# Four chained image layers on eight cores: depthwise taps folded into matmuls, a norm with one trip over the partitions, shifted planes built in PSUM, the gather table in pieces

## The chip, the cores and the metric

The kernel runs on the 8 cores of one Trainium2 chip. Every core works on one image of the batch of eight and the cores exchange nothing. The time is device microseconds of the slowest core. An engine is named as the profile names it: PE is TensorE (matmuls), PEld its weight loads, DVE is VectorE, ACT is ScalarE, POOL is GpSimd, SP is SyncE, which here only issues DMAs.

## The reference

Four layers follow each other on an image x of 128 channels and 32 by 32 pixels (N = 1024), all in float32.

```python
# L0: linear attention, two 3x3 convolutions, gate
wv = (vsum[:, :, None] + qkv) * denom[:, None, :]
attn = rw @ wv + rb
x = conv3x3(conv3x3(attn, c1) + c1b, c2) * x + x          # + c2b inside
# L1: three dilated depthwise-separable convolutions to 16 channels, softmax attention over 1024 positions
x = x + co(softmax(Fp2^T Fp3) applied to Fp1)
# L2: norm over the whole image, 2x2 mean, two 1x1 maps, depthwise 3x3, SiLU, scans
mu = mean(x, (C, H, W)); var = var(x, (C, H, W))
y = (x - mu) * rsqrt(var + 1e-5) * gn_w + gn_b
y = y.reshape(B, C, 16, 2, 16, 2).mean(axis=(3, 5))
y = einsum('oc,bchw->bohw', w_in, y); y, gate = y[:, :64], y[:, 64:]
y = silu(depthwise3x3(y, w_dw))
y = 0.5 * (scan_rows(y) + scan_cols(y)) * sigmoid(gate)   # delta = sigmoid(wd y + bd), value = wv y + bv
x = x + resize_bilinear(w_out @ y, 32, 32)
# L3: squeeze to 32 channels, deformable 3x3 convolution, expand
h = relu(bn1(w1 @ x))
off = conv3x3(h, woff) + boff                             # 18 offsets and 9 masks for each pixel
samp = bilinear(h, pixel + tap + off) * sigmoid(mask)     # 9 taps
out = relu(bn3(w3 @ relu(bn2(conv(samp, w2)))) + x)
```

## The kernel before

The kernel is written engine by engine: one function for each of SP, POOL, PE, ACT and DVE, each a fixed order of instructions, with semaphores `S[...]` counted up by producers and waited on by consumers. Nothing schedules anything: what stands earlier in an engine's function runs earlier on that engine, and a wait holds back all that stands behind it there. The whole image of a core lies in SBUF (128 channels on the partitions, 1024 pixels in the free dimension); most steps run in two halves of 512 pixels, one PSUM bank each (`bank(i)`).

The change lies in L2 and L3, which begin when `x2` (the output of L1) is written, half by half.

**L2.** DVE takes `bn_stats` of both halves of `x2` and aggregates them per channel (L891). A matmul with a matrix of 1/128 (`mean`) brings the mean over the channels to every partition (L501); DVE forms each channel's variance around that mean (L894 to L897); a second matmul averages these (L503); DVE, one square root on ACT (L673) and DVE again turn the result into a scale and a shift, which L909 applies to the pooled image, giving `y0` (128 by 256). POOL meanwhile pools `x2` and builds `w2d`, a block matrix for L3. One matmul with `winY` (L507, the 64 channels twice) and one with `winG` (L508, the gate) follow. ACT copies the first into a padded tile `ypad` (L678, and L679, which turns rows into columns for the second 64 partitions). Nine DVE steps then do the depthwise convolution, one tap each (L915, L918). A sigmoid on ACT (L683) and a product on DVE (L920) give `y2`; two matmuls `wd` and `wv` (L516, L517) feed the scans along rows (first 64 partitions) and columns (last 64). The sum of the scans times the gate (L936, L937) goes through `wout` (L522), ACT scales it to `zp` (L690), and DVE resizes it into `x3` in four steps (L943 to L952).

PE has little to do here, and `running(b, n)` (L464) puts n matmuls on it whose result nobody reads. They stand in PE's order like any others.

**L3.** The squeeze `w1` is a sum of two matmuls per half: one on `x2` early (L511), one on `x3` at the end (L528). Its weights stand four times side by side, so that the 32 channels come out on four groups of 32 partitions. `S4` holds four copies of the squeezed image with a border of one pixel, each shifted by 0 or 1 in y and x. ACT (L701) and DVE (L963, L971) write it in eight pieces of 32 partitions, each with scale, bias and ReLU of the batch norm. When all eight are there, `offsets(0)` (L533) makes the first half's offsets, then nine transposes (L553) turn `S4` into `quads`, whose rows hold the four corners that a bilinear sample needs. ACT and DVE copy them out of PSUM (L709, L973), and SP writes them as one DMA of 576 KB to a table in HBM (L232). `offset_columns` (L541) turns the offsets, and some twenty small DVE steps (L981 to L1011) make row numbers `ix` and weights `wq`. POOL then issues 72 indirect DMAs (9 taps, 8 tiles of 128 pixels; L283), each of which gathers 128 rows of 512 bytes. DVE weighs and sums what lands (L1018, L1021, L1024) in parts of four tiles, the last tap in parts of 4, 2 and 2 tiles; PE adds up the taps (L564), and a short tail follows.

POOL starts the gathers after these two waits:

```python
pool.wait_ge(S["table_in"], 16)
pool.wait_ge(S["ix"], a // HT + 1)
```

## Time and profile before

| | us |
|---|---|
| median of 3 runs | 246.88 |
| lowest and highest | 244.54, 247.55 |
| the profiled execution | 246.05 |
| its slowest core (0), first to last instruction | 244.2 |
| what lies around the span (launch and end) | 1.85 |
| spans of the other cores | 238.4 to 242.5 |

The printed page is that of core 7 (span 240.6 us); the views quoted below are those of core 0, the slowest, unless they say otherwise. A row of a timeline gives start, length, engine, line, operation, output and input, shape, and in brackets the idle time before it with what ended it. A matmul of float32 counts as two records.

### The profile page before, as it was taken

To read this page: it belongs to the slowest core of one execution; us is meant where nothing else is said; L and a number is where in the kernel's file an instruction comes from. 1 tells how busy PE (TensorE), PEld (TensorE's weight loads), DVE (VectorE), ACT (ScalarE), POOL (GpSimd) and SP (SyncE) were. 2 spreads that over 40 slices of the span, in tenths; PEclk is the share of its full clock that TensorE was granted. 3 is DMA by queue.
4 is the path that set the end of the run, shared out by engine and by line. 5 is a ranking of instruction groups with operands and counts; after the bars stand their busy time and mean duration, and the time that the engine had idled before them with its cause. 6 is when DMAs were issued, how large, how long until landed. Compare 5 with 4: busy or idle time off the path is not lost.

```text
span 240.6 us, 1648 instructions; the slowest of 8 cores (238.4 to 244.2 us)
## 1 busy us (share of the span) xinstructions
PE 130.3 (54%) x541; PEld 83.9 (35%) x541; DVE 112.3 (47%) x238; ACT 55.1 (23%) x112; POOL 82.1 (34%) x100
## 2 busy tenths in 40 slices
PE   0499879999999899987977710102012021020230
PEld 0597757777653534555654410000000000000010
DVE  0574590132587941073759573335433453345432
ACT  2485130201657345534014410000000000000002
POOL 9100000000000000035004047777777777777700
PEclk9999979999999957997799975555555555555555
DMA  6910000000000000000000032211111211111102
GB/s 193 283 64 0 3 1 0 0 3 1 0 0 0 0 0 3 0 0 0 0 3 0 30 80 55 56 55 55 55 55 55 55 55 55 55 55 55 55 11 87
DMA packets 4488, 9.18 MB, mean 38 GB/s; under 512 B 1280, under 2 KB 2432, under 8 KB 4352
## 3 DMA queue, kind: packets, MB, share of 16 engines
q0 software_dynamic: 2304, 4.72, 6.8%
q10 hardware_dynamic: 576, 2.39, 3.1%
q1 hardware_dynamic: 1600, 1.97, 3.1%
q8 instruction: 4, 0.07, 0.1%
q14 instruction: 4, 0.03, 0.1%
HBM read 7.96 MB, written 1.11 MB: 38 GB/s over the span
## 4 chain that ended last, share of the span: by engine, by line
PE 40%; DVE 22%; issue 18%; POOL 9%; DMA 5%; ACT 4%; DVEq 0%; SPq 0%
PE psum L365 12%; POOL G L283 9%; DVE kvt L1021 6%; PE psum L293 4%; DVE G L1018 4%; PE psum L392 4%; DMA wa<-in_first 3%; PE psum L436 2%; DVE mx L852 2%; PE psum L444 2%; PE psum L403 2%; DMA quad_table<-work 2%; PE psum L299 2%; DVE E L1024 1%; PE psum L464 1%
## 5 line engine op out<-in xcount | busy, mean ns | idle before, releaser
L283 POOL DMA_INDIRECT G<-quad_table,ix x72 | 68.1, 946 | 29.3 <-issue 19.2
L564 PE MATMUL psum<-E,w2d 128*128 128x256 f32 x16 | 9.7, 712 | 74.6 <-issue 74.6
L1018 DVE TENSOR_TENSOR G<-G,psum 128x512 f32<-128x512 f32 (+1 forms) x19 | 12.5, 660 | 50.4 <-DMA G<-quad_table,ix 50.4
L259 POOL TENSOR_TENSOR work<-x 128x256 f32<-128x256 f32 x2 | 1.4, 716 | 99.3 <-DVE x L885 99.3
L564 PEld LDWEIGHTS psum<-E,w2d 128*128 128x128 f32 x16 | 4.0, 312 | 79.7 <-issue 79.7
L365 PE MATMUL psum<-attn,c 128*128 128x512 f32 x108 | 28.3, 426 | 3.1 <-ACT c L619 2.7
L365 PEld LDWEIGHTS psum<-attn,c 128*128 128x128 f32 x108 | 21.5, 200 | 9.4 <-issue 3.4
L718 ACT ACTIVATE kvt<-psum,bnb,bns 128x256 f32<-128x256 f32 x1 | 0.6, 565 | 92.6 <-PE psum L564 92.6
L464 PE MATMUL psum<-xs,identr 128*128 128x512 f32 x60 | 18.6, 432 | 0.6 <-DVE work L929 0.6
L1021 DVE TENSOR_REDUCE kvt<-G 128x128 f32<-128x512 f32 (+1 forms) x19 | 18.5, 973 | 0.6
L464 PEld LDWEIGHTS psum<-xs,identr 128*128 128x128 f32 x60 | 11.5, 196 | 4.6 <-DVE work L929 1.0
L852 DVE TENSOR_REDUCE mx<-psum 128x1 f32<-128x1024 f32 x8 | 9.5, 1220 | 2.1 <-PE psum L415 2.1
L293 PE MATMUL psum<-wkvq,xs 128*128 128x256 f32 x24 | 5.5, 421 | 9.0 <-DVE xs L731 9.0
L392 PE MATMUL psum<-x1p,wf 128*96 128x512 f32 x36 | 9.1, 411 | 0.0
L436 PE MATMUL psum<-f 96*128 96x512 f32 x16 | 7.9, 554 | 1.2 <-DVE f L864 0.9
L275 POOL TENSOR_TENSOR res<-x 128x512 f32<-128x512 f32 x2 | 2.6, 1292 | 17.1 <-DVE x L952 17.1
L293 PEld LDWEIGHTS psum<-wkvq,xs 128*128 128x128 f32 x24 | 5.2, 328 | 9.0 <-DVE wkvq L731 9.0
L840 DVE COPY Y<-psum 32x512 f32<-32x512 f32 (+3 forms) x9 | 5.9, 654 | 2.3 <-PE psum L392 2.0
L392 PEld LDWEIGHTS psum<-x1p,wf 128*96 128x96 f32 x36 | 5.9, 164 | 3.0
L803 DVE SCALAR_TENSOR_TENSOR attn<-psum,wt,attn 128x512 fp32r<-128x512 f32 x2 | 1.4, 749 | 11.5 <-ACT attn L626 11.5
L436 PEld LDWEIGHTS psum<-f 96*128 96x128 f32 x16 | 3.7, 246 | 8.0 <-issue 3.3
L415 PE MATMUL psum<-f 96*128 96x512 f32 x16 | 6.1, 479 | 0.5 <-DVE mx L852 0.5
(218 smaller groups left out, 225.1 us busy)
## 6 DMA issues: line engine op xcount, KB each, us to landing
G<-quad_table,ix POOLq DMA_INDIRECT x72
wt<-in_rest ACTq DMA_DIRECT2D x1, 1120.0 KB, 12.6
G<-in_convs SPq DMA_DIRECT2D x1, 576.0 KB, 11.7
G<-in_convs ACTq DMA_DIRECT2D x1, 576.0 KB, 13.5
quad_table<-work SPq DMA_DIRECT2D x1, 576.0 KB, 4.3
xin<-in_x SPq DMA_DIRECT2D x1, 512.0 KB, 5.9
wa<-in_first ACTq DMA_DIRECT2D x1, 385.0 KB, 6.3
out_x<-res SPq DMA_DIRECT2D x1, 256.0 KB
```

Of the source, the lines that this page charges most:

```text
L283: pool.indirect_dma_start(G[:, k, t, :], None, table, bass.IndirectOffsetOnAxis(ap=ix[:, TAPS * t + k:TAPS * t + k + 1], axis=0)).then_inc ...
L293: m = mm(out, lhsT(i), rhs(j), start=start and n == 0, stop=stop and n == 2)
L365: m = mm(bank(banks[h]), cw[:, i, tap * C:(tap + 1) * C], attn[:, j, dy + HR * h:dy + HR * h + HR, dx:dx + W], start=n == 0, stop=n == 26)
L392: m = mm(bank(3 * h + n)[0:96, :], wf[:, i, dx].rearrange("p y r -> p (y r)"), x1p[:, part, image_rows(h), c0:c0 + W], start=dx == 0 and p ...
L415: m = mm(bank(b + h), f2[:, 128 * t:128 * (t + 1)], half_of(f3, h), start=True, stop=True)
L436: mm(softmax_bank(9 * g + 1 + j), f3[:, 128 * j:128 * (j + 1)], half_of(f2, g), start=True, stop=True)\
L464: mm(bank(b), identr[:], half_of(xs[:, 0, :], 0), start=True, stop=True)
L564: mm(bank(2)[:, 0:T * CB], w2d[:, k, :], flipped[k], start=k == 0, stop=k == TAPS - 1).then_inc(S["conv_ps"], 1)
L840: v.tensor_copy(Y[s, i, to, :], image(bank(3 * h + n)[s, :], W)[:, fr, :]).then_inc(S["Yv"], 1)
L852: v.tensor_reduce(mx[:, t:t + 1], bank(b, 2), AX_X, ALU.max).then_inc(S["mx"], 1)
L1018: v.tensor_tensor(four, four, wq[:, a:b, k, :].unsqueeze(3).to_broadcast([128, b - a, 4, CB]), ALU.mult).then_inc(S["gw"], 1)
L1021: v.tensor_reduce(part.rearrange("p (t c) -> p t c", c=CB), four.rearrange("p t g c -> p t c g"), AX_X, ALU.add)\
```

## The change

Six things are done at once.

- **Taps folded.** POOL multiplies `winY` with the nine taps early in the kernel (`wy`, nine matrices of 128 by 128 in a free part of `G`, written after the weights have landed). `y0` is written into a zero-padded tile `y0p`, and nine matmuls, each with its own weights and a shifted view of `y0p`, add up the depthwise convolution in bank 4 (`y1`). `ypad`, its two ACT copies and the nine DVE steps go. The sigmoid reads PSUM. The column half of `wd` and `wv` reads `y2` transposed, in tiles of 64 by 64.
- **Norm in one trip.** The mean of the first half (`mv0`) is brought to all partitions early (`pivot`); the deviation from it and its square go through `mean` in one matmul of two columns.
- **Planes shifted in PSUM.** The scale of bn1 goes into the weights (`w1f`), its bias into a matmul of one row (`b1row` with `inside`, which is 1 inside the border and 0 on it). The four shifted copies are built in PSUM in three chunks of rows (15, 10, 9), with tiles of 32 output partitions. ACT and DVE then write `S4` with one ReLU per chunk, border included. The transposes that prepare `w1f` and `b1row` stand in L1.
- **Offsets ahead of table blocks.** The nine table tiles go in three pieces (3, 4, 2) with a DMA each, and `offsets(0)` stands after the first piece's transposes.
- **Small steps.** `base` is lowered by a half, so that the rounding takes one step, and the copy `offT` goes.
- **Last tap in four parts** of 4, 2, 1 and 1 tiles.

The weight block `in_rest` grows from 1120 KB by nine times 64 columns for the taps, less some others: 2743 columns in place of 2240. The number and places of the `running` matmuls change.

On PE, between the last matmul of L1 and `wd`, there stands before (`mv` and `gs` are the norm's columns, `work` holds `y0` and `y2`, L464 are the `running` matmuls):

```order
L299 MATMUL psum<-wt,rcol 128x128 x4
L464 MATMUL psum<-xs,identr 128x512 x8
L501 MATMUL psum<-mv,mean 128x1
L503 MATMUL psum<-gs,mean 128x1
L464 MATMUL psum<-xs,identr 128x512 x4
L507 MATMUL psum<-work,wt 128x256
L508 MATMUL psum<-work,wt 128x256
L511 MATMUL psum<-x,wt 128x512 x2
L464 MATMUL psum<-xs,identr 128x512 x12
L516 MATMUL psum<-work,wt 128x256
L517 MATMUL psum<-work,wt 128x256
```

In the same place there stands now (`G` is where the folded taps `wy` lie, L515 are the bias rows, L521 the squeeze in four tiles of 32, L500 the `running` matmuls):

```order
L563 MATMUL psum<-mv,mean 128x1
L515 MATMUL psum<-inside,b1row 32x510 x4
L521 MATMUL psum<-x,w1f 32x14x32 x2
L521 MATMUL psum<-x,w1f 32x15x32 x2
L500 MATMUL psum<-xs,identr 128x512 x2
L569 MATMUL psum<-gs,mean 128x2
L500 MATMUL psum<-xs,identr 128x512 x6
L574 MATMUL psum<-y0p,G 128x256 x9
L576 MATMUL psum<-y0p,wt 128x256
L500 MATMUL psum<-xs,identr 128x512 x3
L581 MATMUL psum<-work,wt 64x256
L582 MATMUL psum<-work,wt 64x256
```

The nine tap matmuls stand where `winY` stood, the first chunk of the squeeze has moved ahead of the norm's second matmul, and the other two chunks stand behind `wd` and `wv`.

On PE, from `wout` to the last offsets, there stands before:

```order
L522 MATMUL psum<-work,wt 128x256
L464 MATMUL psum<-xs,identr 128x512 x8
L528 MATMUL psum<-x,wt 128x512 x2
L464 MATMUL psum<-xs,identr 128x512 x8
L533 MATMUL psum<-S,wt 32x512 x4
L553 MATMUL psum<-wt,S 128x128 x9
L541 MATMUL psum<-wt,xin 128x27 x4
L533 MATMUL psum<-S,wt 32x512 x4
L541 MATMUL psum<-wt,xin 128x27 x4
```

And now:

```order
L590 MATMUL psum<-work,wt 128x256
L500 MATMUL psum<-xs,identr 128x512 x8
L521 MATMUL psum<-x,w1f 32x14x32 x2
L521 MATMUL psum<-x,w1f 32x15x32 x2
L521 MATMUL psum<-x,w1f 32x10x32 x4
L521 MATMUL psum<-x,w1f 32x8x32 x2
L521 MATMUL psum<-x,w1f 32x7x32 x2
L600 MATMUL psum<-wt,S 128x128 x3
L607 MATMUL psum<-S,wt 32x512 x4
L600 MATMUL psum<-wt,S 128x128 x6
L615 MATMUL psum<-wt,xin 128x27 x4
L607 MATMUL psum<-S,wt 32x512 x4
```

The squeeze on `x3` comes in three chunks, the eight `running` matmuls between squeeze and offsets are gone, and the nine transposes are split around `offsets(0)`.

The diff, cut to what the text speaks of:

```diff
@@ sync
-            sp.wait_ge(S["quads_a"], 2)
-            sp.wait_ge(S["quads_v"], 1)
-            sp.dma_start(table.rearrange("(t p) c -> p t c", p=QP), quads).then_inc(S["table_in"], 16)
+            tiles = table.rearrange("(t p) c -> p t c", p=QP)
+            for n, (a, b) in enumerate(PIECES):
+                if n == 1:
+                    sp.wait_ge(S["quads_v"], 1)
+                else:
+                    sp.wait_ge(S["quads_a"], n // 2 + 1)
+                sp.dma_start(tiles[:, a:b, :], quads[:, a:b, :]).then_inc(S["table_in"], 16)
@@ gpsimd
+            pool.wait_ge(S["wt_in"], 16)
+            dwr = w("dwr").rearrange("p (k o) -> p k o", k=TAPS)
+            for i in range(2):
+                g.tensor_tensor(wy[:, :, INNER * i:INNER * i + INNER], w("winY").unsqueeze(1).to_broadcast([128, TAPS, INNER]), dwr,
+                                ALU.mult).then_inc(S["wy"], 1)
...
-            pool.wait_ge(S["table_in"], 16)
             for n, (k, a, b) in enumerate(parts):
                 if k == 0:
                     pool.wait_ge(S["ix"], a // HT + 1)
+                if n == 0:
+                    pool.wait_ge(S["table_in"], 16 * 3)
@@ tensor
+            def plane(c, g, inner):
+                dy, dx = divmod(g, 2)
+                r0, r1 = CHUNKS[c]
+                if not inner:
+                    return bank(1 + c)[32 * g:32 * g + 32, 0:(r1 - r0) * QS], inside[0:1, r0 + dy:r1 + dy, dx:dx + QS]
+                lo, hi = max(r0, 1 - dy), min(r1, H + 1 - dy)
+                out = image(bank(1 + c)[32 * g:32 * g + 32, 0:(r1 - r0) * QS], QS)
+                return out[:, lo - r0:hi - r0, 1 - dx:W + 1 - dx], slice(lo - 1 + dy, hi - 1 + dy)
+            def biases(c):
+                for g in range(4):
+                    out, ones_in = plane(c, g, False)
+                    mm(out, b1row[0:1, 32 * g:32 * g + 32], ones_in, start=True, stop=False)
+            def squeezed(c, img, stop):
+                for g in range(4):
+                    out, rows = plane(c, g, True)
+                    m = mm(out, w1f[:, 32 * g:32 * g + 32], img[:, rows, :], start=False, stop=stop)
+                return m
...
+            for tap in range(TAPS):
+                m = mm(y1, wy[:, tap, :], y0p[:, tap // 3:tap // 3 + h2, tap % 3:tap % 3 + w2], start=tap == 0, stop=tap == TAPS - 1)
+            m.then_inc(S["y1"], 1)
+            mm(bank(5)[:, 0:NP], w("winG"), y0, start=True, stop=True).then_inc(S["gate_ps"], 1)
+            running(6, 3)
             pe.wait_ge(S["y2"], 1)
+            for b, name in ((6, "wd"), (7, "wv")):
+                mm(bank(b)[rows, 0:NP], w(name)[rows, rows], y2[rows], start=True, stop=True)
+                mm(bank(b)[cols, 0:NP], w(name)[cols, cols], image(y2[cols], w2).rearrange("p a b -> p b a"),
+                   start=True, stop=True).then_inc(S["dv_ps"], 1)
...
+            pe.wait_ge(S["s4a"], 1)
+            quad_tiles(0)
+            pe.wait_ge(S["s4v"], 1)
             offsets(0)
+            pe.wait_ge(S["s4a"], 2)
+            quad_tiles(1)
+            quad_tiles(2)
             offset_columns(0)
             offsets(1)
             offset_columns(1)
@@ scalar
+            act.wait_ge(S["y1"], 1)
+            a_(es, y1, ACT.Sigmoid).then_inc(S["es"], 1)
+            act.wait_ge(S["gate_ps"], 1)
             a_(gate, bank(5)[:, 0:NP], ACT.Sigmoid).then_inc(S["gate"], 1)
...
+            for c in (0, 2):
+                act.wait_ge(S["w1_ps"], c + 1)
+                r0, r1 = CHUNKS[c]
+                a_(S4f[:, QS * r0:QS * r1], bank(1 + c)[:, 0:(r1 - r0) * QS], ACT.Relu).then_inc(S["s4a"], 1)
+            act.wait_ge(S["tab_ps"], 1)
+            a_(quad_rows(0), quad_bank(0), ACT.Copy).then_inc(S["quads_a"], 1)
+            act.wait_ge(S["off4_ps"], 1)
+            a_(half_of(off4, 0), bank(4), ACT.Identity, bias=vec("boff")).then_inc(S["off4"], 1)
+            act.wait_ge(S["tab_ps"], 3)
+            a_(quad_rows(2), quad_bank(2), ACT.Copy).then_inc(S["quads_a"], 1)
```

## Rows read from the trace of the kernel before

**Rows 1.** The cores: span and mean granted TensorE clock, the slowest.
```profile
core 0: 244.2 us, clock 0.745
```

**Rows 2.** Line L283, the gathers: ns min/median/max, first and last start.
```profile
L283 POOL DMA_INDIRECT G<-quad_table,ix x72: 940/944/1128, 142.7 to 231.5; - x72
```

**Rows 3.** The chain that ended last, 106 to 146 us: start, length, what.
```profile
106.85 1.17 PE psum L299 x8
...
110.22 0.22 DVE mv L891
...
110.58 0.37 PE psum L501 x2
...
113.36 0.54 DVE work L909
...
113.94 1.22 PE psum L507 x2
115.16 0.85 PE psum L508 x2
...
119.43 3.01 PE psum L464 x12
122.44 0.45 PE psum L516 x2
...
122.91 0.48 ACT work L685
...
126.09 0.42 DVE work L936
...
126.54 0.59 DVE work L937
...
136.04 1.07 PE psum L533 x8
137.10 1.03 PE psum L553 x8
...
138.94 3.43 DMA quad_table<-work
...
142.65 1.13 POOL G L283
```

**Rows 4.** Timeline of DVE, the taps, the resize and the first row numbers.
```profile
116.47 4.13 DVE L918 SCALAR_TENSOR_TENSOR work<-ypad,wt,work 128x256 f32<-128x256 f32 x8
121.08 0.42 DVE L920 TENSOR_TENSOR work<-work 128x256 f32<-128x256 f32 x1 [0.49 <-ACT work L683]
...
129.59 2.50 DVE L952 SCALAR_TENSOR_TENSOR x<-work 128x256 f32<-128x256 f32 x4
...
140.91 0.24 DVE L999 TENSOR_SCALAR ix<-ixf,wt 128x36 uint32<-128x36 f32 x1
```

**Rows 5.** Timeline of PE, the turned offsets of the first half.
```profile
138.07 0.97 PE L541 MATMUL psum<-wt,xin 128*128 128x27 f32 x8
```

**Rows 6.** Windows: us, busy PE, PEld, DVE, ACT, POOL (records), clock, DMA share, GB/s.
```profile
113.00:114.00 1.00, 0.06 (x1) 0.06 (x1) 0.85 (x3) 0.82 (x2) 0.68 (x2) 0.50 0.00 0
...
119.00:120.00 1.00, 1.00 (x4) 0.64 (x3) 0.93 (x3) 0.00 (x0) 0.00 (x0) 0.61 0.00 0
```

**Rows 7.** Line L952, the resize: ns min/median/max, first and last start.
```profile
L952 DVE SCALAR_TENSOR_TENSOR x<-work x4: 416/422/1487, 129.6 to 130.6; 128x256 f32<-128x256 f32 x4
```

**Rows 8.** Timeline of POOL at the same time.
```profile
130.50 1.31 POOL L275 TENSOR_TENSOR res<-x 128x512 f32<-128x512 f32 x1 [16.76 <-DVE x L952]
```

**Rows 9.** Timeline of DVE early in L0, the second scaling of the keys.
```profile
16.68 0.69 DVE L748 TENSOR_TENSOR kvt<-kvt,krn 128x512 f32<-128x512 f32 x1
```

**Rows 10.** DMA issues, core 0: engine, size, us from issue to landing.
```profile
wt<-in_rest ACTq DMA_DIRECT2D x1, 1120.0 KB, 13.5
```

**Rows 11.** The chain of waits at the end, from the last gather's landing.
```profile
234.16 0.43 DVE G L1018
...
234.62 0.60 DVE kvt L1021
```

More of the change, by code:

```diff
@@ L154, in build @@
         S4 = sb("S4", [128, H + 2, W + 2])
-        offT = sb("offT", [128, T, 27])
+        S4f = S4[:].rearrange("p a b -> p (a b)")
+        w1s = sb("w1s", [128, C])
+        w1f = sb("w1f", [128, C])
+        b1row = sb("b1row", [1, C])
+        inside = sb("inside", [1, H + 3, W + 3])
         quads = work[0:QP, 0:QT * 128].rearrange("p (t c) -> p t c", t=QT)
@@ L507, in _ @@
-            mm(bank(4)[:, 0:NP], w("winY"), y0, start=True, stop=True).then_inc(S["yw_ps"], 1)
-            mm(bank(5)[:, 0:NP], w("winG"), y0, start=True, stop=True).then_inc(S["yw_ps"], 1)
-            for h in range(2):
-                mm(bank(1 + h), w("w1T"), half_of(x2[:].rearrange("p a b -> p (a b)"), h), start=True, stop=False)
-            for tap in range(TAPS - 1):
-                pe.wait_ge(S["y1"], tap + 1)
-                running(3, 2 - tap % 2)
-            pe.wait_ge(S["y2"], 1)
@@ L521, in _ @@
+            running(4, 6)
             pe.wait_ge(S["yg"], 2)
             mm(bank(0)[:, 0:NP], w("wout"), yg, start=True, stop=True).then_inc(S["z2_ps"], 1)
-            running(3, 8)
-            for h in range(2):
-                pe.wait_ge(S["rs"], 2 * h + 2)
-                mm(bank(1 + h), w("w1T"), half_of(x3[:].rearrange("p a b -> p (a b)"), h), start=False, stop=True)\
-                    .then_inc(S["w1_ps"], 1)
+            running(4, 8)
+            for c in range(3):
+                pe.wait_ge(S["rs"], 4 if c else 2)
+                squeezed(c, x3, True).then_inc(S["w1_ps"], 1)
@@ L530, in offsets, with quad_tiles @@
+            def quad_tiles(n):
+                for t in range(*PIECES[n]):
+                    m = nc.tensor.transpose(bank(5 + n)[0:QP, (t - PIECES[n][0]) * 128:(t - PIECES[n][0] + 1) * 128],
+                                            S4f[:, QP * t:QP * (t + 1)], w("ident"))
+                m.then_inc(S["tab_ps"], 1)
             def offsets(h):
@@ L649, in _ @@
             a_(spare[:, 1:2], ones[:, 0:1], ACT.Exp)
+            act.wait_ge(S["w1c_ps"], 2)
+            a_(w1f[:], bank(0)[:, 0:128], ACT.Copy).then_inc(S["w1c"], 1)
+            a_(b1row[:], bank(0)[0:1, 128:256], ACT.Copy).then_inc(S["w1c"], 1)
             act.wait_ge(S["f1T_ps"], 1)
@@ L690, in _ @@
                 a_(zp[:, :, dst], z[:, :, src], ACT.Copy, scale=1.0 / 64).then_inc(S["zp"], 1)
-            act.wait_ge(S["zeroed"], 13)
-            act.wait_ge(S["consts"], 19)
-            for h in range(2):
-                act.wait_ge(S["w1_ps"], h + 1)
-                for grp in range(ACT_SHIFTS[h]):
-                    dy, dx = divmod(grp, 2)
-                    s = slice(32 * grp, 32 * grp + 32)
-                    y = 1 - dy + HR * h
-                    a_(S4[s, y:y + HR, 1 - dx:W + 1 - dx], image(bank(1 + h)[s, :], W), ACT.Relu, scale=bns[s, 0:1],
-                       bias=bnb[s, 0:1]).then_inc(S["s4a"], 1)
@@ L711, in _ @@
-            act.wait_ge(S["off4_ps"], 2)
-            a_(half_of(off4, 1), bank(4), ACT.Identity, bias=vec("boff")).then_inc(S["off4"], 1)
-            for h in range(2):
-                act.wait_ge(S["offT"], h + 1)
-                a_(em[:, HT * h:HT * h + HT, :], offT[:, HT * h:HT * h + HT, 18:27], ACT.Sigmoid).then_inc(S["em"], 1)
+            for c in (0, 2):
+                act.wait_ge(S["w1_ps"], c + 1)
+                r0, r1 = CHUNKS[c]
+                a_(S4f[:, QS * r0:QS * r1], bank(1 + c)[:, 0:(r1 - r0) * QS], ACT.Relu).then_inc(S["s4a"], 1)
@@ new lines, in _ @@
+            act.wait_ge(S["tab_ps"], 1)
[4 more added lines that the diff above has]
+            a_(quad_rows(2), quad_bank(2), ACT.Copy).then_inc(S["quads_a"], 1)
+            act.wait_ge(S["off4_ps"], 2)
+            a_(half_of(off4, 1), bank(3), ACT.Identity, bias=vec("boff")).then_inc(S["off4"], 1)
@@ L717, in _ @@
+            for h in range(2):
+                act.wait_ge(S["ixs"], 7 * h + 1)
+                a_(em[:, HT * h:HT * h + HT, :], turned(h)[:, :, 18:27], ACT.Sigmoid).then_inc(S["em"], 1)
+            act.wait_ge(S["consts"], 19)
             act.wait_ge(S["conv_ps"], TAPS)
@@ L919, in _ @@
+            v.tensor_scalar(y0, image(p2, w2), gs[:, 11:12], gs[:, 5:6], ALU.mult, ALU.add).then_inc(S["y0"], 1)
             dve.wait_ge(S["es"], 1)
```

208 lines of the change are left out of this document (97 added, 111 removed).

## The prediction, made before the changed kernel ran

> **What bounds the kernel now.** I read the cores first: core 0 ends last [rows 1], and its 244.2 us of span stand in the 246.05 us of the profiled execution, which is 0.83 us under the median of 246.88. Then the line of the gathers: 72 indirect DMAs start between 142.7 and 231.5 us, so one every (231.5 - 142.7) / 71 = 1.25 us, of which 0.94 is POOL at work [rows 2]. That one rate fills the last 102 us but for a short tail, and the change does not touch it. What ends earlier before 142.65 ends the kernel earlier by as much. Then the chain of waits from the end of L1's statistics to the first gather, and in it who is late where. The norm takes 113.90 - 110.22 = 3.68 us, with two trips to PE and one to ACT [rows 3]. From `y0` to `wd` the chain names PE: `winY` and `winG` take 1.22 and 0.85 us where a matmul of the same 256 columns takes 0.45 later (`wd`) [rows 3]. The windows tell why: TensorE's granted clock is 0.50, its level of 1.2 GHz, from 113 us to about 119.8 (0.61 in the last window is a half for 0.78 us and full for the rest), and in the first of these windows PE is busy for 0.06 us: it had run out of work around the norm [rows 6]. Beside it the nine DVE taps run to 120.6 and `y2` to 121.50 [rows 4]; `wd` starts only at 122.44, behind `running` matmuls that PE worked off at half clock. From the end of `x3` at 132.09 [rows 4] to the first gather at 142.65 it is one chain without slack: planes, offsets, transposes, copy, DMA [rows 3].
>
> **The norm.** Removed from the chain: one trip to PE, 0.37 and its hops (110.44 to 110.97, 0.5), and two small steps of DVE, at L891's 0.22 each. Added: a copy of the pivot, 0.22. Gain 0.7, between 0.3 and 0.9 [rows 3]. It holds only if PE is free in time. L1's last matmuls (L299) end at 108.02; the norm's matmul is due four small DVE steps after 110.22, at about 111.1. In between PE now runs pivot (0.37), four bias rows (1.07, as four tiles of 32 outputs took in L533), the first squeeze (1.07) and two `running` (at most 0.25 each, as the twelve in a row show): 3.0 us into 3.1 [rows 3]. There is no slack: what these cost beyond that delays the norm one for one.
>
> **Taps as matmuls.** Nine matmuls at full clock are 9 x 0.45 = 4.05 (the row of `wd`, which also had to load its own weights), 0.15 to drain, 0.48 for the sigmoid out of PSUM (L685), 0.43 for `y2` (L920), 0.12 of hops: 5.2 from `y0` to `wd`. PE itself has `winG` and three `running` behind the taps and is free at 4.05 + 0.45 + 0.75 = 5.25, so no later. Before, it was 122.44 - 113.90 = 8.5. Gain 3.3. The clock is the choice here: I take full, since PE now has work for all but about 0.5 of the 5 us before the taps, where the last microsecond held 0.06 before. The half is a rival below.
>
> **The column half read transposed.** No row shows PE reading with such a step. DVE took 0.59 for the same transposed read that costs 0.42 straight (L937 against L936) [rows 3]; by that ratio `wd` costs 0.2 more, and I take that, between 0 and 0.45 (twice). By the Trainium skill (SBUF — State Buffer, Door 1: The DMA port swizzle) consecutive reads inside one 16-byte line are free and each step to a new line pays; every step here is 64 bytes. Without a penalty the sum would be 0.2 better, with the doubling 0.25 worse.
>
> **Chunks 1 and 2 behind `wd` and `wv`.** Twice four tiles of 340 and 320 and twice of 306 and at most 256 columns: 1222 of 512 columns at 1.07 are 2.55 us; six `running` at most 1.5; `wd` and `wv` 0.9. Together 4.95 at most, against 127.13 - 122.44 = 4.7 until `yg` [rows 3]. Hidden, with nothing to spare: I take 0, between 0 and 0.3. A change of tile shape shows no gap: L533 ends at 137.11 and L553, with another shape, starts at 137.10 [rows 3].
>
> **The table.** Counted from the end of `x3`. Before: 3.95 us of planes (to 136.04), 1.07 offsets, 1.03 transposes, 0.8 copy, 3.43 DMA, 0.28 to POOL: 10.56 [rows 3, 4]. Now: two chunks of squeeze (1.2), in whose shadow ACT writes the first; the second and third chunk's ReLU (0.55) beside three transposes (0.35); offsets from 1.7 to 2.75; four transposes to 3.2, DVE copies them out by 3.95; two more transposes and ACT's copy, behind its 0.7 on the offsets, by 4.0. SP issues at 3.95 and 4.35. The last two pieces are 384 of 576 KB. With 3.43 for 576 KB they land 2.3 us after the first of the two issues if all of that is bytes, and 3.43 if none is; I take 2.9, so 6.9, and the gather at 7.2. The row numbers come next: offsets at 2.75, ACT 0.7, columns 1.0 from 3.5 [rows 5], then DVE, which took 2.1 from the last column (139.04) to the row numbers (141.15), less 0.45 for the two steps that go [rows 4, 5]: 6.2, hidden by 0.7. Gain 10.55 - 7.2 = 3.35, between 2.8 and 3.9.
>
> **The tail.** Behind the last gather DVE multiplied and summed 256 columns in 0.43 + 0.60 [rows 11] and turned the result. Half the columns save at most half, some 0.6 with the turn; fixed parts stay. I take 0.4, between 0.1 and 0.6.
>
> **What is added early.** POOL builds `wy` when the weights have landed, 13.5 us after an issue in the first two microseconds [rows 10], and perhaps 1 us later for 22% more bytes: at about 15 to 16 us. PE first waits for them behind the products with `m2`, well after the keys' scaling at 16.68 [rows 9], so the bytes themselves cost nothing. But `wy` is two POOL products of 576 columns, by L275's 1.31 for 512 [rows 8] about 1.45 each, and they meet DVE. L952 shows what that can do: three of its steps took 0.42, and the one that began at 130.6, just after POOL's add had begun at 130.50, took 1.49, to the end of that add [rows 7, 8]. Both read two operands from SBUF. The second scaling of the keys does too, at the time when `wy` is built, and PE waits for it. The cost is 0 if they miss each other, 1.4 if it waits out a whole product; I take 0.7. The transposes for `w1f` in L1 stand where PE waits for DVE's row maxima: nothing.
>
> **The sum.** 0.7 + 3.3 - 0.2 + 3.35 + 0.4 - 0.7 = 6.85. From the profiled execution 246.05 - 6.85 = 239.2, from the median 240.0; I forecast **239.6**. With the terms' bounds its own range is 237.8 to 241.6.
>
> **Rivals.**
>
> *The clock falls before the taps.* For it: it did in this place before [rows 6], and the bias rows use one row of the array, of which no row of this trace tells what it does for the clock. Against it: the gaps are filled. Half the clock for 6.8 us costs at most 3.4 us, and less where it falls late or rises early; I take 2.0: 241.6, up to 243.0.
>
> *The clock falls in the table stage.* The eight `running` before the offsets are gone, and PE waits for DVE and ACT up to the last squeeze. Some 4.4 us of PE work lie on the chain there; at half clock for part of it 1 to 3.4, I take 2.2: 241.8.
>
> *The bias tiles do not share the array.* The four tiles of one L533 group overlap (four matmuls of 512 columns in 1.07, one alone is 2 x 0.45) [rows 3], but those read all 128 rows; a tile of one row is not shown. One after another the first four cost 4 x 0.9 = 3.6 in place of 1.07, all of it ahead of the norm, and the others 4.5 in place of 1.35, ahead of `wout`: 5.7 worse, 245.3. Should PE, doing this, also fall to half clock, the extra doubles to 11.4, and the kernel is slower than before: 251.0. It turns from gain to loss where the twelve bias matmuls cost 6.85 more than I count. The Trainium skill (TensorE: Matmul & The Clock Gate, Part 3: Packing small matmuls — row/col tiling) says that a weight load overlaps running matmuls only where the row group differs, and these four share theirs; by that rule it would be this case, but L533's tiles share theirs too, and the trace speaks against it.
>
> **How the numbers follow.** Forecast 0.62; clock before the taps 0.15; clock in the table stage 0.12; bias tiles in a row 0.07 at full clock (245.3) and 0.04 at half (251.0, up to 254 with the taps at half too). Two per cent, about what a measurement of this kernel can tell from no change, is 241.9 and 251.8. Faster by more: 0.62 x 0.97 + 0.15 x 0.6 + 0.12 x 0.5 = 0.75; slower by more 0.03; the rest 0.22. The range from 237.2 to 243.2 leaves out the bias tiles and the ends of the others, some 0.17.
>
> **What would show it.** In the changed kernel's trace the clock stays at 1.00 from L1's end through the taps, the taps end 4.2 us after `y0`, and `wd` starts 5.2 after it. The bias rows take about 1.1 for four. The first gather starts some 7.2 us after the last step of `x3`, behind the third table piece and not behind the row numbers. L748's second row is longer than 0.69, with POOL's product beside it. The gathers keep their 1.25 us. I am wrong if the first gather on core 0 starts later than about 138 us, and the two stages say which term it was.

## The result, and the profile after

The changed kernel takes 243.03 us (median of 4 runs, 242.78 to 243.79) and the kernel before, on the same chip, 247.22 (244.54 to 247.88). The ratio is 0.985, with an interval of 0.981 to 0.990. Ratios and intervals leave out executions in which one die ran longer at a lower clock or which lay over 1.5% above the fastest; medians are of all executions. 4.2 us are won where 6.85 were forecast, and 0.985 stands against a forecast ratio of 0.971 (239.6 to 246.88): a gain clear of noise, but under two per cent. 243.03 lies 0.2 us inside the stated range, and outside the one that the terms' bounds give.

The cores of the profiled execution (242.80 us), span and mean granted clock:

```profile
core 0: 237.8 us, clock 0.770
...
core 4: 239.2 us, clock 0.749
```

Core 4 is now the last. The stages of the slowest core of each kernel (core 0 before, core 4 after; each length is the difference of two rows of a timeline), and beside them what the mean of all eight cores won. "Statistics" is the start of L1's last `bn_stats`:

| stage | before | after | won | won, mean of 8 | forecast |
|---|---|---|---|---|---|
| first instruction to the end of the split of x | 10.72 | 8.86 | 1.86 | -0.08 | - |
| from there to L1's last statistics | 98.77 | 99.98 | -1.21 | -1.44 | -0.7 |
| statistics to `y0` (the norm) | 4.40 | 3.92 | 0.48 | 0.46 | 0.7 |
| `y0` to `dl` (taps, `wd`) | 9.02 | 6.37 | 2.65 | 2.69 | 3.3 - 0.2 |
| `dl` to `yg` (scans) | 4.21 | 4.21 | 0 | -0.02 | 0 |
| `yg` to `zp` (`wout`) | 0.79 | 2.79 | -2.00 | -1.37 | 0 |
| `zp` to `x3` | 4.18 | 4.19 | 0 | -0.01 | 0 |
| `x3` to the first gather | 10.56 | 7.62 | 2.94 | 3.52 | 3.35 |
| first gather to the last output row | 97.82 | 97.53 | 0.29 | 0.25 | 0.4 |

The sum is 5.0 on the slowest cores, as the spans say (244.2 less 239.2), and 4.0 on the mean (241.0 less 237.0). The first line is no work of the change: the weights land at different times on different cores in both kernels, core 0 before was the last of its eight and core 4 after the first, and the 1.86 us are luck. Around the span lie 3.6 us in this execution and 1.8 in the others of the same kernel, so 5.0 of span are 3.25 between the two profiled executions. From the last statistics to `x3` the lengths agree within 0.03 us on all cores wherever no fall of the clock lies in them; the causes below are read from such lengths, core by core, rather than from the time of the slowest of eight.

**The taps.** Timeline of core 0 of the changed kernel, statistics to `dl` (start, length, engine, line, output and input, and the idle time before):

```profile
106.02 1.06 PE L515 MATMUL psum<-inside,b1row 1*32 1x510 f32 x8
107.01 1.01 PE L521 MATMUL psum<-x,w1f 128*32 128x448 f32 x8
...
109.04 0.38 PE L569 MATMUL psum<-gs,mean 128*128 128x2 f32 x2 [0.35 <-DVE gs L967]
...
110.89 0.51 DVE L982 TENSOR_SCALAR y0p<-work,gs 128x256 f32<-128x256 f32 x1
111.45 4.15 PE L574 MATMUL psum<-y0p,G 128*128 128x256 f32 x18 [0.53 <-DVE y0p L982]
115.64 0.38 ACT L750 ACTIVATE work<-psum 128x256 f32<-128x256 f32 x1 [3.92 <-PE psum L574]
...
116.06 0.42 DVE L985 TENSOR_TENSOR work<-psum,work 128x256 f32<-128x256 f32 x1 [4.66 <-ACT work L750]
116.67 0.43 PE L581 MATMUL psum<-work,wt 64*64 64x256 f32 x1
...
117.12 0.60 PE L582 MATMUL psum<-work,wt 64*64 64x256 f32 x1
...
117.76 0.47 ACT L754 ACTIVATE work<-psum,wt 128x256 f32<-128x256 f32 x1 [1.30 <-PE psum L582]
```

The bias rows (L515) overlap as [rows 3] let expect: four matmuls of one row in 1.06 us. PE waits for DVE ahead of the norm's matmul, not DVE for the bias rows. The nine taps take 4.15 us and `wd` starts 5.27 behind `y0`. But `dl` starts 1.09 behind `wd`, where it was 0.47 in the chain before [rows 3], or 0.63 counted as here from the start of the product's own row (L516, 122.28 to 122.91), which overlaps the matmul ahead of it. Of the four products the two that read the column half (L582) take 0.60 for a pass that costs L581 0.38.

**`wout`.** The same timeline of core 0, further on:

```profile
118.52 0.77 PE L515 MATMUL psum<-inside,b1row 1*32 1x340 f32 x8
119.22 0.75 PE L521 MATMUL psum<-x,w1f 128*32 128x320 f32 x8
119.90 0.72 PE L515 MATMUL psum<-inside,b1row 1*32 1x306 f32 x8
120.54 0.63 PE L521 MATMUL psum<-x,w1f 128*32 128x256 f32 x8
121.10 2.69 PE L500 MATMUL psum<-xs,identr 128*128 128x512 f32 x6
121.39 0.60 DVE L1002 TENSOR_TENSOR work<-work 64x256 f32<-64x256 f32 x1
...
123.59 1.06 PE L590 MATMUL psum<-work,wt 128*128 128x256 f32 x2
...
124.68 0.55 ACT L759 ACTIVATE work<-psum 128x256 f32<-128x256 f32 x3 [6.45 <-PE psum L590]
```

`yg` is written at 121.99, and `wout` (L590) stands behind six filling matmuls until 123.59. The windows of core 0 show why these take 2.69 us (columns as in [rows 6]):

```profile
120.00:121.00 1.00, 1.00 (x16) 0.20 (x15) 0.93 (x3) 0.00 (x0) 0.00 (x0) 1.00 0.00 0
121.00:122.00 1.00, 1.00 (x7) 0.74 (x4) 0.96 (x2) 0.00 (x0) 0.00 (x0) 0.70 0.00 0
122.00:123.00 1.00, 1.00 (x4) 0.80 (x3) 0.00 (x0) 0.00 (x0) 0.00 (x0) 0.50 0.00 0
```

The granted clock falls to 0.50, the 1.2 GHz level, with PE busy all the time (no gap between its records from `wd` on), behind products of one row and of 32 columns. On cores 3, 5 and 7 it stays at 1.00; there `yg` to `zp` is 1.24 us, and core 3 shows the queue without the clock:

```profile
123.87 1.66 PE L500 MATMUL psum<-xs,identr 128*128 128x512 f32 x6
124.16 0.60 DVE L1002 TENSOR_TENSOR work<-work 64x256 f32<-64x256 f32 x1
...
125.37 0.59 PE L590 MATMUL psum<-work,wt 128*128 128x256 f32 x2
```

So the queue alone costs 1.24 - 0.79 = 0.45 us, and on the five other cores the clock 1.4 to 1.6 more. Five is not fixed: three more profiled executions below have the same order from the taps to `wout` (the folded taps late, table and tail, the changed kernel again), and in them the clock falls here on four, three and two of eight cores. On all 14 of 32 cores it falls 4.36 to 4.78 us behind the start of `wd`, without a gap in PE's records.

**Early.** POOL's two products for the folded taps and DVE's two scalings of the keys, core 0 of the changed kernel:

```profile
15.62 3.24 POOL L287 TENSOR_TENSOR G<-wt 128x576 f32<-128x576 f32 x2 [7.51 <-DMA wt<-in_rest]
15.65 1.94 DVE L810 TENSOR_TENSOR kvt<-kvt,krn 128x512 f32<-128x512 f32 x1
17.70 1.70 DVE L810 TENSOR_TENSOR kvt<-kvt,krn 128x512 f32<-128x512 f32 x1
```

The two products apart, ns shortest/median/longest and first and last start, in the view of that tile:

```profile
L287 POOL TENSOR_TENSOR G<-wt x2: 1422/1639/1856, 15.6 to 17.0; 128x576 f32<-128x576 f32 x2
```

The scalings took 0.69 each before, on all cores [rows 9]. Six cores have both stretched (1.67 to 1.94), cores 4 and 6, where the first scaling began 0.4 and 0.8 us ahead of POOL, only the second (1.61, 1.44). PE waits for both.

**The table.** Core 0 from the last step of `x3`:

```profile
126.37 2.51 DVE L1017 SCALAR_TENSOR_TENSOR x<-work 128x256 f32<-128x256 f32 x4
...
135.01 0.24 DVE L1047 TENSOR_SCALAR ix<-ixf,wt 128x36 uint32<-128x36 f32 x1
```

The row numbers are ready 6.37 us behind `x3` (forecast 6.2). The first gather waits for the table and starts at 7.62 (forecast 7.2). The chain that ended last on core 0, from the last table piece on:

```profile
133.33 2.34 DMA quad_table<-work
135.67 0.02 issue
135.69 0.02 POOLq L317
135.71 0.79 issue
136.50 1.16 POOL G L319
```

The table has landed 6.79 us behind `x3`, where 6.9 was forecast; what is late is POOL. In the chain of core 0 before, one row lies between the landing and the gather:

```profile
142.38 0.28 issue
```

From landing to gather it is 0.28 us on all eight cores before and 0.83 on all eight after, and 0.83 on all cores of every later run. Before, the gather itself held the wait for the table; now that wait is an instruction of its own (L317), since the change put it behind the wait for `ix`, and the gather follows it. That the order of the two waits costs the 0.55 us is argued: no run swaps them alone.

**The tail.** Timeline of core 4, the last part, now one tile:

```profile
229.49 0.29 DVE L1066 TENSOR_TENSOR G<-G,psum 128x128 f32<-128x128 f32 x1 [0.30 <-DMA G<-quad_table,ix]
229.81 0.37 DVE L1069 TENSOR_REDUCE kvt<-G 128x32 f32<-128x128 f32 x1
```

0.66 us in place of the 0.43 and 0.60 of [rows 11].

### The profile page after: what moved, and what is told of

Read it like the earlier page. It is cut to its first block, busy times and chain, and to the rows that moved or that the text cites. A ratio compares the mean times of both kernels' runs of the same rounds, so it can differ in the third digit from the quotient of the medians.

```text
span 237.2 us, 1767 instructions; the slowest of 8 cores (233.5 to 239.2 us)
## 1 busy us (share of the span) xinstructions
PE 130.9 (55%) x604; PEld 82.1 (35%) x604; DVE 107.3 (45%) x228; ACT 51.9 (22%) x109; POOL 86.4 (36%) x104
## 3 DMA queue, kind: packets, MB, share of 16 engines
q10 hardware_dynamic: 576, 2.65, 3.7%
## 4 chain that ended last, share of the span: by engine, by line
PE 41%; DVE 20%; issue 18%; POOL 11%; DMA 5%; ACT 4%; SPq 0%; DVEq 0%; ACTq 0%; POOLq 0%
PE psum L401 12%; POOL G L319 11%; DVE kvt L1069 5%; PE psum L428 4%; DVE G L1066 3%; PE psum L329 3%; DMA wa<-in_first 3%; PE psum L472 3%; DVE mx L918 2%; PE psum L480 2%; PE psum L439 2%; PE psum L335 2%; PE psum L574 2%; PE psum L500 2%; DMA G<-quad_table,ix 1%
## 5 line engine op out<-in xcount | busy, mean ns | idle before, releaser
L634 PE MATMUL psum<-E,Y 128*128 128x256 f32 x16 | 9.7, 711 | 73.0 <-issue 56.3
L1066 DVE TENSOR_TENSOR G<-G,psum 128x512 f32<-128x512 f32 (+2 forms) x20 | 12.7, 633 | 48.9 <-DMA G<-quad_table,ix 48.5
L634 PEld LDWEIGHTS psum<-E,Y 128*128 128x128 f32 x16 | 4.0, 312 | 78.1 <-issue 60.0
L1069 DVE TENSOR_REDUCE kvt<-G 128x128 f32<-128x512 f32 (+2 forms) x20 | 18.6, 932 | 0.7
L500 PE MATMUL psum<-xs,identr 128*128 128x512 f32 x36 | 12.9, 468 | 0.0
L500 PEld LDWEIGHTS psum<-xs,identr 128*128 128x128 f32 x36 | 7.6, 221 | 2.8 <-issue 1.4
```

What stands on the lines that cost most here:

```text
L500: mm(bank(b), identr[:], half_of(xs[:, 0, :], 0), start=True, stop=True)
L634: mm(bank(2)[:, 0:T * CB], w2d[:, k, :], flipped[k], start=k == 0, stop=k == TAPS - 1).then_inc(S["conv_ps"], 1)
L1066: v.tensor_tensor(four, four, wq[:, a:b, k, :].unsqueeze(3).to_broadcast([128, b - a, 4, CB]), ALU.mult).then_inc(S["gw"], 1)
L1069: v.tensor_reduce(part.rearrange("p (t c) -> p t c", c=CB), four.rearrange("p t g c -> p t c g"), AX_X, ALU.add)\
```

## The experiments

**Folded taps late.** POOL is held back by `pool.wait_ge(S["wl"], 3)` until DVE has split the convolutions' weights.

> The changed kernel with GpSimd's two products that build the folded taps moved behind VectorE's last weight split (a wait on wl at 3, some 33 us), so that they lie beside the convolutions. In the changed kernel's profile the two scalings of the keys take 0.69 us each where GpSimd is idle and 1.44 to 1.94 us beside the products, on cores 4 and 6 one of them, on the six others both. Theory 1 (the two engines hold each other up, and the keys are on the path): both rows are 0.69 again on all cores, the first convolution starts 2.0 us sooner on six cores and 0.9 sooner on two, and the time falls by 1.5 to 2.2 us from 243.0, to 240.8 to 241.5. Rival: the scalings are hidden by the matmuls that follow, or the time goes to a later wait for the taps or for VectorE beside the products: 242.5 to 243.5. A second rival: starting sooner moves the two falls of the clock, and the slowest core gains 1 us or nothing.

Measured: 241.95 us (median of 4), ratio 0.984 (0.978 to 0.991) to a kernel before of 245.67 on that chip; the changed kernel's own ratio was 0.985, so the time of the slowest core shows no gain. All sixteen scalings take 0.69 again; the timeline of core 0:

```profile
15.55 0.69 DVE L811 TENSOR_TENSOR kvt<-kvt,krn 128x512 f32<-128x512 f32 x1
16.36 0.69 DVE L811 TENSOR_TENSOR kvt<-kvt,krn 128x512 f32<-128x512 f32 x1
...
34.02 2.87 POOL L288 TENSOR_TENSOR G<-wt 128x576 f32<-128x576 f32 x2 [25.93 <-DVE c L794]
```

The two engines hold each other up: shown. Mean over cores, the stretch from the split of x to L1's statistics falls from 98.47 to 96.78 us, 1.7, of 1.84 that the stretched rows had too much. For the time the second rival is right: the slowest core of the profiled execution was one on which the clock fell both early and ahead of `wout`.

**No filling matmuls ahead of `wout`.**

```diff
-            running(4, 6)
             pe.wait_ge(S["yg"], 2)
```

> The changed kernel without the six filling matmuls between chunk 2 and wout (running(4, 6)); nothing else differs. In the changed kernel's profile wout starts 0.6 us behind yg's last product on cores 3, 5 and 7, whose granted clock stays at 1.00 there, and 1.6 to 1.9 us behind it on cores 0, 1, 2, 4 and 6, whose clock stands at 0.50 for some 3 us. Theory 1 (length of the queue): the chunks end some 0.8 us ahead of yg, so wout starts at once, yg to zp is 0.8 to 0.9 us on every core in place of 1.24 and 2.7, and the time falls by 1.5 to 1.9 us from the changed kernel's 243.0, to 241.1 to 241.5. Rival (the clock): what is queued is only part, the clock falls all the same in this stretch or in the one behind it, wout itself takes 1.06 in place of 0.59 us, or the matmuls behind x3 run at half clock; then 242 to 243.

Measured: 242.68 us, ratio 0.987 (0.980 to 0.995). `wout` starts at once, but `yg` to `zp` is 1.31 us on all eight cores, since the clock now falls on all eight and `wout` itself is slow (core 0):

```profile
121.18 1.22 PE L589 MATMUL psum<-work,wt 128*128 128x256 f32 x2 [0.85 <-DVE work L1001]
```

Both theories hold a part: the queue is gone, the clock's 0.5 us stays. 0.79 is reached nowhere.

**Chunks 1 and 2 behind `wout`.** The loop over `biases(c)` and `squeezed(c, x2, False)` takes the place of `running(4, 8)`.

> The changed kernel with chunks 1 and 2 (bias rows and first products) behind wout, in place of the eight filling matmuls there; the six ahead of wout stay. Theory 1 (length of the queue): TensorE has 1.7 us of work between the two products of the scan and wout, 3.4 us of time, so wout starts at yg's end, yg to zp is 0.8 us in place of 2.7, and the chunks (2.9 us at full clock in the changed kernel's profile) fit ahead of x3's first rows, some 3.6 us behind wout's start: 241.1 to 241.3. Rival (the clock): TensorE idles some 1.7 us ahead of wout, the clock falls to 0.50, wout takes 1.06 us and the chunks 5.8, so that x3's own products come 1 to 2 us late and what is won ahead of wout is lost behind it: 242 to 243.5. A third: the fall in the changed kernel came from the one-row and 32-column products being next to each other; then it falls here too, behind wout, and x3's own products run at half clock: 242.

Measured: 243.07 us, ratio 0.981 (0.970 to 0.992). `yg` to `zp` is 0.79 on seven cores, but `x3` to the first gather is 8.2 to 8.5 us on four and 10.7 on a fifth. These five are the ones on which the clock falls at `wout` or behind it; on the three others it is 7.63 to 7.80. The rivals are right that it falls here too, but which of them is not shown: the chunks stand here now, and PE is also idle for 1.84 us ahead of `wout`.

**Both late.**

> The chunks late and the folded taps late, both edits of the two runs ahead of this one. Theory 1: they lie in different stretches and add up: 243.0 less 1.9 less 2.0 is 239.1, within 238.6 to 239.6, and both kernels are beaten; that is the time that the prediction named, reached by putting right the two terms that it mis-sized. Rival: one of the two gains nothing because of the clock: 241.

Measured: 241.14 us, ratio 0.978 (0.972 to 0.985), 2 us short of the sum. `yg` to `zp` is 0.79 on all cores, and `x3` to the gather 8.1 to 9.7. The clock falls behind `wout` on all eight, and PE is again idle for 1.84 us ahead of it. The timeline of core 3, behind its `wout`, shows chunk products at half clock, and at the end of the last row `x3`'s own products with them:

```profile
122.33 1.25 PE L522 MATMUL psum<-x,w1f 128*32 128x320 f32 x8
...
124.69 4.48 PE L522 MATMUL psum<-x,w1f 128*32 128x256 f32 x32
```

**Whole matmuls in place of the one-row products.** In chunks 1 and 2 `running(4, 3)` stands for `biases(c)`.

> The changed kernel with the one-row bias products of chunks 1 and 2 left out (so the output is another one) and three whole filling matmuls in each one's place, 0.83 us for 0.77 and 0.72: the queue ahead of wout is as long as before, and only what TensorE does in it differs. Theory 1 (the one-row products bring the clock down): the granted clock stays at 1.00 from the taps to x3 on all cores and yg to zp is 1.3 us on all eight, where five had 2.7. Rival 1 (the 32-column products, or the small tiles of wd and wv, do it): it falls on about five cores again. Rival 2 (it is the length of TensorE's full work since the norm, whatever the work): it falls on more than five, or sooner.

Measured (one run, 243.22 us): the granted clock is 1.00 on all eight cores in every window from 110 to 134 us, and `yg` to `zp` 1.70 on each. That is longer than the 1.3 expected since up to the next product three fillers take 0.90 us where the bias rows took 0.70 and 0.64. Theory 1 fits: no fall on eight cores, where the stretch with the one-row products lost the clock on 14 of 32; it is one profiled execution. That they suffice alone is not shown, as the next run has them and no fall either.

**`wd` and `wv` with a straight read**, in two whole products and in four small ones:

> The changed kernel with wd and wv as two whole 128 by 128 products of y2 as it stands; this leaves out the transposition of the column half, so the output is another one. Read by lengths between rows of each core, not by the time of one run. In the changed kernel y2's end to dl's start is 1.28 us on every core, in the kernel before 0.47 from the product's start. Theory (the four small products with the strided read cost it): y2 to dl falls to 0.65 to 0.70 us, by 0.6, and since the products also end 1 us sooner (1.9 us of TensorE in the changed kernel, 1.2 as two whole ones at the rate of wout's 0.59), chunks and filling end sooner too and yg to zp falls from 1.24 to 0.8 on the cores at full clock. Rival: the transposed read is not what is slow, and y2 to dl stays over 1.1.

> The changed kernel with wd and wv in their four 64 by 64 products, but the column half read as it stands; the transposition is left out, so the output is another one. It splits the 0.6 us between y2 and dl into the strided read and the small tiles. Theory 1 (the strided read): y2 to dl is 0.65 to 0.75 us as with two whole products. Theory 2 (four products in place of two, and a product of wv's or wd's second half waiting for the first): it stays at 1.1 to 1.3. The two 64-column products were costed at 0 to 0.45 us in the prediction.

Measured (lengths alone are used): `y2` to `dl` is 0.79 us with two whole products, 0.88 with four, 1.28 in the changed kernel, on every core within 0.01. The strided read costs 0.40, the small tiles 0.09. With the straight read the four products overlap in pairs (timeline of core 0, four small ones):

```profile
118.41 0.38 PE L581 MATMUL psum<-work,wt 64*64 64x256 f32 x1
118.42 0.38 PE L582 MATMUL psum<-work,wt 64*64 64x256 f32 x1
```

In both runs the clock stays at 1.00 through `wout` on all cores, with the one-row products in place, and `yg` to `zp` is 0.80 to 0.82. So the strided read has its part in the fall ahead of `wout`, by itself or by the time that it takes: these runs, one profiled execution each, do not tell the two apart.

**The chunks split about `wout`**, with the folded taps late:

```diff
-            for c in (1, 2):
-                biases(c)
-                squeezed(c, x2, False)
-            running(4, 6)
+            biases(1)
+            squeezed(1, x2, False)
+            running(4, 4)
             pe.wait_ge(S["yg"], 2)
             mm(bank(0)[:, 0:NP], w("wout"), yg, ...)
-            running(4, 8)
+            biases(2)
+            squeezed(2, x2, False)
+            running(4, 3)
```

> Folded taps late, as in the run before with that edit, and the chunks split: chunk 1 ahead of wout with four filling matmuls, chunk 2 behind wout with three. Theory (length of the queue, and only that): ahead of wout stand 1.4 and 1.1 us in 3.4, so yg to zp is 0.79 us; behind it 1.4 and 0.8 us in 3.6 us until x3's first rows, so x3 to the first gather stays 7.62, where both chunks behind wout gave 8.1 to 9.7. Sum against the folded taps late alone: 0.45 to 1.9 us by core. Rival (the clock): one-row and 32-column products lower it about 3 us after they begin, wherever they stand; then it falls on some cores between wout and the table, and x3 to the first gather is 8 us or more.

Measured (one run, 239.66 us): `yg` to `zp` 0.79 on all cores, the clock at 1.00 on all of them from the taps to x3's products, and PE idle for 0.93 us ahead of `wout`. `x3` to the gather is 7.62 to 8.23, but not for the clock; see the last section.

**The transposition on the way out.** In that kernel the column products now read `y2` straight and write PSUM with the transposed step:

```diff
-  mm(bank(b)[cols, 0:NP], w(name)[cols, cols], image(y2[cols], w2).rearrange("p a b -> p b a"),
+  mm(image(bank(b)[cols, 0:NP], w2).rearrange("p a b -> p b a"), w(name)[cols, cols], image(y2[cols], w2),
```

> The kernel with the folded taps late and the chunks split, and in it wd's and wv's column products read y2 as it stands and write PSUM transposed, so that the computation is whole again. With the strided read y2 to dl is 1.28 us on every core, with a straight read (transposition left out) 0.88. Theory 1 (only the strided read of SBUF costs): 0.88, and the gain of 0.4 stays down to the first gather. Theory 2 (a strided walk costs TensorE the same on either side): 1.28. Theory 3: a strided write into PSUM costs more than the read, 1.4 or more.

Measured (one run, 240.46 us): `y2` to `dl` is 0.87 to 0.89 on all cores, the whole 0.4. Theory 1, for this length. The pass that took 0.60 (core 0):

```profile
116.22 0.38 PE L582 MATMUL psum<-work,wt 64*64 64x256 f32 x1
116.23 0.38 PE L583 MATMUL psum<-work,wt 64*64 64x256 f32 x1
```

But the products end sooner, PE is now idle for 1.36 to 1.38 us ahead of `wout` (0.93 with the strided read), and behind `wout` the clock falls on five cores, with a straight read and one chunk (core 1):

```profile
118.62 0.70 PE L590 MATMUL psum<-work,wt 128*128 128x256 f32 x2 [1.38 <-DVE work L1004]
...
121.00:122.00 1.00, 1.00 (x3) 0.52 (x2) 0.96 (x4) 0.00 (x0) 0.06 (x1) 0.50 0.00 0
```

On these five the first table piece is issued 0.06 to 0.14 us later behind `x3` than on the three others.

**One transfer for the table, three parts for the last tap.**

> The changed kernel with two parts undone that lie in different stretches: the table written by one transfer once all three pieces are copied, and the last tap in three parts (4, 2, 2) in place of four. Read by lengths: x3's end to the first gather (7.62 us in the changed kernel, 10.56 before), and the first gather to the last row of the output (97.5 to 97.8 on even cores and 94.9 to 95.2 on odd ones in the changed kernel, 97.8 and 95.4 before). Theory of the prediction: the pieces let the table land sooner, worth 0.5 us or more, so 8.1 to 8.6; the fourth part is worth 0.4 us, so 97.9 and 95.4. Rival for the table: in the changed kernel the last two pieces leave within 0.1 us of each other and the first gather waits for the last of them, so one transfer in their place lands as soon (3.43 us from issue in the kernel before): 7.6 to 7.9, and all of the 2.9 us comes from the shifted planes and the order ahead of it. Rival for the tail: 97.6 and 95.0, the fourth part gives nothing.

Measured (one run, 243.53 us): `x3` to the gather 8.38 to 9.28 us, 8.72 on the mean, for 7.61 to 7.89, 7.69 on the mean, in the changed kernel (7.88 on the mean when it ran again), and from there to the end 97.8 to 98.6 on even cores and 95.3 on odd ones. The prediction's theory holds for both; the pieces are worth 0.8 to 1.0, the fourth part about 0.3. Core 0:

```profile
131.92 0.39 SPq L255 DMA_DIRECT2D quad_table<-work  x1
136.20 1.15 POOL L316 DMA_INDIRECT G<-quad_table,ix  x1 [7.02 <-DMA quad_table<-work]
```

**All repairs, and the changed kernel beside them**, five rounds on one chip:

> All the repairs in one kernel: folded taps late, chunks split about wout, wd's and wv's column products writing transposed. The lengths between rows say: 2.0 us for the keys on most cores, 0.45 to 1.9 us ahead of wout, 0.4 us between y2 and dl, so 2.9 to 4.3 us off the changed kernel on every core. Theory (these three terms are what the prediction mis-sized, and they add up): a median of 239.0 to 240.0, ratio to the kernel before 0.965 to 0.975, and each core's span some 3.5 us shorter than that core's in the changed kernel, taken over its runs. Rival (the slowest of eight cores is set by falls of the clock in the first 100 us, which no repair touches): the spans of the cores fall on the mean, the median of the slowest by less than 2 us, to 241 to 242.

> The changed kernel once more, without an edit, so that the one ahead of it has its partner on the same chip: 243.0 us again, ratio 0.985; above the repaired one by 2.9 to 4.0 us by the theory of the run ahead, by 1 to 2 by its rival.

Measured: 239.77 us (238.31 to 240.99) against 241.71 (240.57 to 243.93), with 245.57 for the kernel before; ratios 0.974 (0.969 to 0.979) and 0.983 (0.978 to 0.989). The repaired kernel is the lower of the two by 1.9 us, 0.8%, though one run of the changed kernel lies below two of its own. The changed kernel's 241.71 is not the 243.0 that was expected of it. The spans of all cores, over the six runs of each, fall by 2.6 us on the mean, 236.2 to 233.6, the median of the slowest by 1.9: between the theory and its rival. The rival's reason is seen in the changed kernel's chains, the first convolution of core 4 and of core 0, whose matmuls the repairs leave as they are:

```profile
33.14 14.88 PE psum L401 x54
```

```profile
34.22 13.44 PE psum L401 x54
```

1.4 us lie between a core whose clock falls there and one whose does not; before, all eight took 14.7 to 14.9. In the repaired kernel's profiled execution the clock still falls behind `wout`, on two cores, behind as much idle time as in the run ahead.

## Why the prediction missed, step by step

- **"Hidden, with nothing to spare: I take 0, between 0 and 0.3"** (chunks 1 and 2 behind `wd` and `wv`) is the step that failed: 0.45 us on three cores, 1.9 to 2.0 on five. The sum was 4.95 into 4.7, so 0.25 stood over and was taken as 0. On core 3, at full clock, the chunks take 2.58 us and the six `running` 1.50, as counted; `wd` and `wv` take 1.85 for 0.9 (1.01 in the run with the straight read and the transposed write). That makes 5.93 us against 5.32 until `yg`, which itself came 0.6 later. The larger part, on the five other cores, is the clock, for which the sum had no term in this stretch: the rivals placed a fall ahead of the taps or in the table stage, it came between the two, and neither stage had one in the profiled run.
- **"What is added early ... I take 0.7"**, up to 1.4, was mis-sized: the stretched rows cost 0.75 to 2.26 us, 1.84 on the mean (1.49 when the kernel ran again). The row it went by ([rows 7, 8]) showed the mechanism, but only the second scaling was counted; two products in a row catch both. The Trainium skill (SBUF — State Buffer, Who interferes with whom) says that VectorE and GpSimd share a pair of ports under an exclusive lock, and that a VectorE instruction with two SBUF inputs contends with a GpSimd one that reads SBUF. The trace agrees: on core 0 the first product ends at 17.04 and the second at 18.86, and the scalings end 0.55 behind each, most of their own 0.69; POOL's second product, which meets the end of the first scaling, grows from 1.42 to 1.86.
- **"The column half read transposed"**, 0.2 within 0 to 0.45: 0.49, of which 0.40 is the read. The sentence of the Trainium skill on 16-byte lines, set beside it, pointed the right way.
- **The norm**: 0.48, not 0.7; the trip that went was replaced in part by two more steps of DVE at 0.21 each. **The table**: 2.94 on the slowest core, not 3.35. Planes, pieces and landing came as counted; the term that failed is "0.28 to POOL", which is 0.83 now. On the mean 3.52 were won all the same, as the transfer before took 4.08 to 4.40 us on six cores and 3.43 on core 0, from which the term was read: that is luck. **The tail**: 0.3, not 0.4.
- **The taps** were right in mechanism and size (5.27 for 5.2, clock at 1.00), and so were the bias tiles: four in 1.06 us, against the rival from the rule on weight loads and row groups (TensorE: Matmul & The Clock Gate, Part 3: Packing small matmuls — row/col tiling, of the Trainium skill). Here the tiles share their row group and overlap all the same; the measurement decides.

By means over the cores the forecast of 6.85 falls short by 2.85: the chunks 1.37, the early part 0.74 (1.44 for 0.7), taps and read 0.41 (2.69 for 3.1), the norm 0.24, the tail 0.15, the remaining stages 0.11, and the table 0.17 the other way. The time itself went 4.2 and the mean span 4.0.

Two of the prediction's own bounds were loose. Its terms' bounds add up to 242.1 on the upper side, not to the 241.6 that it gives. And its sign of being wrong, a first gather on core 0 behind 138 us, did not show: it started at 136.50, 6.15 us earlier than before, 0.67 of them from weights that landed sooner there, which is luck; core 4 had become the slowest.

## What to carry to other kernels

Work that is put "into a gap" on an in-order engine has a deadline: sum it at the rate of its own shapes and with half the clock, and put into the gap only what fits then. Too little is no repair either: with PE idle for 1.36 us ahead of `wout` the clock fell behind it on 7 of 16 cores. Ask of a step that is moved to an idle engine which instruction of another engine it will meet, and count every such instruction. In a program whose time is that of the slowest of eight cores, read the lengths between rows core by core; they repeat to a few hundredths where the time moves by a per cent.

## What the hardware showed that was not expected

- The granted clock fell with PE busy in every record, on 14 of 32 cores, in a stretch of strided reads, one-row products and 32-column products ahead of `wout`. Ahead of `wout` it did not fall with whole matmuls in place of the one-row ones, nor with a straight read, nor with one chunk in place of two, on eight cores or more each.
- Behind `wout` it fell where PE had been idle ahead of it: on none of eight cores with 0.93 us of idle time, on 7 of 16 with 1.36, and at `wout` or behind it on 13 of 16 with 1.84. These runs differ in more than that, so the idle time as the cause is not shown.
- A product that reads SBUF with a step of 64 bytes takes 0.60 us a pass for 0.38; one that writes PSUM with that step takes 0.38. The Trainium skill (SBUF — State Buffer, Door 1: The DMA port swizzle) says that any non-contiguous access to PSUM slows matmuls significantly; for this write of 256 float32 from 64 rows, a run here shows none.
- The table's landing seems to take longer on two cores of a pair that write at the same time. In the run with split chunks cores 2 and 3 issue within 0.06 us of each other, each counted from its own first instruction, and wait 8.2 us from `x3`, core 1 alone 7.64, all else alike. Core 2, then core 1:

```profile
127.47 2.71 SPq L258 DMA_DIRECT2D quad_table<-work  x3
...
133.45 1.15 POOL L320 DMA_INDIRECT G<-quad_table,ix  x1 [6.87 <-DMA quad_table<-work]
```

```profile
129.49 2.71 SPq L258 DMA_DIRECT2D quad_table<-work  x3
...
134.88 1.15 POOL L320 DMA_INDIRECT G<-quad_table,ix  x1 [6.29 <-DMA quad_table<-work]
```

From the first issue to the gather that is 5.98 us against 5.39. The kernel before has the same pattern: cores 2 and 3, 4 and 5, 6 and 7 issue within 0.28 to 0.45 us of each other and their 576 KB land in 4.08 to 4.40 us; cores 0 and 1 issue 3.53 us apart and land in 3.43 and 3.45. That the two writes contend is argued, not shown: no run moves one of them, and how the cores' starts lie to each other is not on record.
